# Key logits ahead of the FFN, masks ahead of the roundings, attention's products ahead of the quantised turns, and 64-row value products on row tiles

**Profiler page.** How to read it: one execution, slowest core, us unless ns; L and a number is a source line. 1 busy time by engine, 2 the same in 40 slices (tenths; PEclk the granted TensorE clock), 3 DMA queues, 4 the chain that set the end, 5 groups by cost and what they waited for, 6 DMA issues and landing times.

```text
span 251.4 us, 5123 instructions
## 1 busy us (share of the span) xinstructions
PE 217.6 (87%) x1774; PEld 178.5 (71%) x1774; DVE 173.1 (69%) x519; ACT 132.5 (53%) x308; POOL 68.5 (27%) x103
## 2 busy tenths in 40 slices
PE   0788996959999999989899898998998999989641
PEld 0225774459999999877778777977887779788521
DVE  5899997689969835723648479298395593774881
ACT  1664462034755604686757548466666494575120
POOL 7777816000641211010114032050050130300440
PEclk9999999989999999999999999999999999999975
DMA  5899999600000006000000000100100101001012
GB/s 148 257 251 268 209 215 219 119 2 3 1 1 3 0 10 118 0 0 3 0 4 1 24 23 0 47 0 0 47 0 6 41 0 47 3 3 47 3 29 66
DMA packets 11448, 13.93 MB, mean 55 GB/s; under 512 B 3367, under 2 KB 9928, under 8 KB 11048
## 3 DMA queue, kind: packets, MB, share of 16 engines
q1 hardware_dynamic: 9734, 11.53, 20.1%
q0 software_dynamic: 864, 1.77, 2.9%
q10 hardware_dynamic: 834, 0.42, 0.7%
HBM read 10.53 MB, written 2.36 MB: 51 GB/s over the span
## 4 chain that ended last, share of the span: by engine, by line
PE 52%; ACT 14%; DMA 11%; SPq 7%; DVE 7%; issue 6%; POOL 0%; DVEq 0%; ACTq 0%; POOLq 0%
PE bank L1264 14%; PE banks L1264 12%; DMA xp<-in_x_dram 11%; PE bank L1158 8%; PE bank L1258 7%; SPq L354 4%; PE bank L1451 4%; ACT arena L563 4%; PE bank L1461 3%; ACT arena L560 3%; ACT arena L559 2%; PE banks L1456 2%; SPq L393 2%; SPq L361 1%; DVE arena L966 1%
## 5 line engine op out<-in xcount | busy, mean ns | idle before, releaser
L1158 PE MATMUL bank<-ident,arena 128*128 128x128 f32 (+1 forms) x158 | 21.4, 274 | 4.3 <-DVE arena L831 2.9
L1264 PE MATMUL bank<-wvoT_a,arena 128*128 128x192 f32 x94 | 23.8, 335 | 0.0
L1264 PE MATMUL bank<-wvoT_b,arena 65*128 65x192 f32 x94 | 23.0, 325 | 0.0
L1158 PEld LDWEIGHTS bank<-ident,arena 128*128 128x128 f32 (+1 forms) x158 | 17.7, 132 | 6.5 <-issue 4.6
L1258 PE MATMUL bank<-wfT,arena 128*128 128x192 f32 x128 | 22.0, 327 | 0.1
L1001 DVE TENSOR_TENSOR rows<-bank,rows 128x384 f32 (+1 forms) x6 | 3.3, 558 | 27.2 <-PE bank L1264 27.2
L697 POOL TENSOR_SCALAR arena<-arena 128x3 f32<-128x3 f32 x6 | 1.2, 198 | 75.0 <-DVE arena L1009 75.0
L1258 PEld LDWEIGHTS bank<-wfT,arena 128*128 128x128 f32 x128 | 20.6, 190 | 0.2 <-issue 0.2
L1264 PE MATMUL banks<-bdk,arena 128*128 128x128 f32 x144 | 19.4, 280 | 1.0 <-ACT arena L563 0.8
L656 POOL DMA_INDIRECT rows<-in_L_txt_wte_dram,idx x18 | 17.6, 977 | 5.3 <-issue 5.3
L1264 PEld LDWEIGHTS banks<-bdk,arena 128*128 128x128 f32 x144 | 17.3, 192 | 2.4 <-issue 2.0
(11 more groups left out here) (277 smaller groups left out, 542.2 us busy)
## 6 DMA issues: line engine op xcount, KB each, us to landing
arena<-n_L_tok_proj_weight_dram SPq DMA_DIRECT2D x6, 480.0 KB, 5.6
xp<-in_x_dram SPq DMA_DIRECT2D x6, 432.0 KB, 24.1
out_dram<-rows SPq DMA_DIRECT2D x7, 192.0 KB
out_dram<-rows SPq DMA_DIRECT2D x9, 96.0 KB
xp<-in_x_dram SPq DMA_DIRECT2D x2, 408.0 KB, 21.9
rows<-arena SPq DMA_DIRECT2D x8, 96.0 KB, 3.2
wval<-in_L_txt_W_val_dram SPq DMA_DIRECT2D x1, 384.0 KB, 6.0
wp<-in_L_txt_W_proj_dram SPq DMA_DIRECT2D x1, 384.0 KB, 10.4
```

Of the source, the lines that this page charges most:

```text
L1158: return nc.tensor.transpose(dst, src, idt[lo:lo + n, lo:lo + n])
L1264: ins = nc.tensor.matmul(dst, a, b, start=(n == 0), stop=(n == len(pairs) - 1))
```

**Starting point.**

| what | value |
|---|---|
| time, median of 3 runs | 253.28 us (252.3 to 256.08) |
| profiled execution: time, span | 253.17 us, 251.4 us |
| TensorE busy over the span | 217.6 us (87%) |
| VectorE, ScalarE, GpSimd busy | 173.1 us (69%), 132.5 us (53%), 68.5 us (27%) |
| mean granted TensorE clock | 0.975 |
| 173.61 to 190.65 us, one period of the loop: PE, DVE, ACT, POOL busy | 16.17, 11.29, 10.80, 3.55 us |
| TensorE's waits for `qT_b` (L577), 139 to 224.5 us | 4.3 us in 5 waits, longest 0.9 |

**Task.**

```python
h = concat([tokenise_patches(x),            # (16, 64, 192), layer norm over 3840, product
            text_trace(x_txt)], axis=1)     # (16, 128, 192), a linear chain through 8 traces
# attention with 12 heads of 16, features of 32
q, k, v = split(layernorm(h) @ qkv_w.T)
f(z) = exp(z @ rand_matrix - 0.5 * sum(z * z)) * M ** -0.5    # z = q * sq or k * sq
attn = f(q) @ f(k).T;  attn = attn / max(sum(abs(attn)), EPS)
h = h + (attn @ v) @ proj_w.T + proj_b
# FFN on 8-bit integers
xi = clip(round(layernorm(h) / 0.02), -128, 127)
h = h + (xi @ weight_t) * 0.0002 + bias
```

**Change tried.** Four things are changed in the loop:

- TensorE does the logits of key tiles 0 and 1 of the next pair at the end of a step, between the quantised turns and the FFN, where they were the first work of the following step.
- TensorE does attention's products ahead of the quantised turns.
- VectorE does `mask_products` ahead of `quantise`.
- The value products of tiles 0 and 2 over the last 64 columns use the two halves of TensorE's rows: tile 0 with partitions 0 to 63, tile 2 with partitions 64 to 127, for which a second copy of the weights (`wvT_hi`) is made once. Tile 1 stays as it was.

```diff
@@ -443,6 +444,8 @@
                 else:
                     if n == 1:
                         nc.scalar.copy(wqkT_b[DB:2 * DB, :], bank[n % 2][0:DB, 0:cols])
+                    if n == 3:
+                        nc.scalar.copy(wvT_hi[DB:2 * DB, :], bank[n % 2][0:DB, 0:D])
                     nc.scalar.copy(dst, bank[n % 2][0:parts, 0:cols]).then_inc(wt_evac, 1)
 
 
@@ -1031,10 +1034,10 @@
                     nc.vector.tensor_scalar(q8[:, 0:3 * D], xn2, MAGIC - 128.0, MAGIC, ALU.max,
                                             ALU.subtract).then_inc(q8_ready, 1)
 
+                if on[1]:
+                    mask_products(s)
                 if on[2]:
                     quantise()
-                if on[1]:
-                    mask_products(s)
                 if on[0] and more(s):
                     normalise_pair(s + 1)
                 if on[1]:
@@ -1401,8 +1404,7 @@
                 second = on == (True, True, False)
                 def key_logits(*tiles):
                     for t in tiles:
-                        if not (second and t < 2):
-                            pe.wait_ge(exp_done, 6 * s - 6 + t - 1)
+                        pe.wait_ge(exp_done, 6 * s - 6 + t - 1)
                         key_tile(t)
 
                 def query_logits(*groups):
@@ -1414,10 +1416,10 @@
                     pe.wait_ge(bd_ready, 1)
                     pe.wait_ge(ident_ready, 2)
                     pe.wait_ge(ffnw_ready, 1)
-                if on[1]:
-                    pe.wait_ge(k_squared, 3 * s)
-                    pe.wait_ge(q_split, 3 * s)
-                    key_logits(0, 1)
+                    pe.wait_ge(k_squared, 3)
+                    pe.wait_ge(q_split, 3)
+                    for t in range(2):
+                        key_tile(t)
                 if on[2]:
                     pe.wait_ge(o_ready, s - 1)
                     pe.wait_ge(kvm_ready, s - 1)
@@ -1474,20 +1476,16 @@
                         pe.wait_ge(tx_evac, PAIRS - 1)
                     else:
                         pe.wait_ge(rows_freed, freed(s, on, "v") - 1)
-                    for t in range(3):
-                        ins = accumulate(bank[t // 2][:, (t % 2) * D:(t % 2 + 1) * D],
-                                         [(rows_of(xT_a, t), wvoT_a[:, 0:D]),
-                                          (rows_of(xT_b[0:DB + 1, :], t), wvoT_b[:, 0:D])])
-                    ins.then_inc(v_mm, 1)
+                    accumulate(bank[0][:, D:2 * D], [(rows_of(xT_a, 1), wvoT_a[:, 0:D]),
+                                                     (rows_of(xT_b[0:DB + 1, :], 1), wvoT_b[:, 0:D])])
+                    for n, t in enumerate((0, 2)):
+                        nc.tensor.matmul(bank[n][:, 0:D], rows_of(xT_a, t), wvoT_a[:, 0:D], start=True, stop=False)
+                    nc.tensor.matmul(bank[0][:, 0:D], rows_of(xT_b[0:DB, :], 0), wvoT_b[0:DB, 0:D],
+                                     start=False, stop=True)
+                    nc.tensor.matmul(bank[1][:, 0:D], rows_of(xT_b[DB:2 * DB, :], 2), wvT_hi[DB:2 * DB, :],
+                                     start=False, stop=True).then_inc(v_mm, 1)
                     if first:
                         text_rows(PAIRS - 1)
-                if on[2]:
-                    pe.wait_ge(q8_ready, s - 1)
-                    pe.wait_ge(b7_evac, freed(s, on, "ffn") - 1)
-                    b7 = bank[7][:, :].bitcast(BF16)
-                    for t in range(3):
-                        ins = quantised_tile(t, q8[:, t * D:(t + 1) * D + 1], b7, b7[:, PT:2 * PT])
-                    ins.then_inc(ct_mm, 1)
                 if on[1]:
                     pe.wait_ge(kvm_ready, s)
                     pe.wait_ge(exp_done, 6 * s)
@@ -1497,7 +1495,19 @@
                     attend_texts()
                     attend_patches()
                 if on[2]:
-
+                    pe.wait_ge(q8_ready, s - 1)
+                    pe.wait_ge(b7_evac, freed(s, on, "ffn") - 1)
+                    b7 = bank[7][:, :].bitcast(BF16)
+                    for t in range(3):
+                        ins = quantised_tile(t, q8[:, t * D:(t + 1) * D + 1], b7, b7[:, PT:2 * PT])
+                    ins.then_inc(ct_mm, 1)
+                if on[1]:
+                    pe.wait_ge(k_squared, 3 * s + 3)
+                    pe.wait_ge(q_split, 3 * s + 3)
+                    for t in range(2):
+                        pe.wait_ge(exp_done, 6 * s + t - 1)
+                        key_tile(t)
+                if on[2]:
                     pe.wait_ge(b7_evac, freed(s, on, "ffn"))
                     pe.wait_ge(rows_freed, freed(s, on, "ffn") - 1)
                     for t in range(3):
@@ -1505,11 +1515,6 @@
                     ins.then_inc(ffn_mm, 1)
             steps(pe, step)
 
-            pe.wait_ge(k_squared, 3 * PAIRS)
-            pe.wait_ge(q_split, 3 * PAIRS)
-            for t in range(2):
-                pe.wait_ge(exp_done, 6 * LAST + t - 1)
-                key_tile(t)
             pe.wait_ge(o_ready, AHEAD + 1)
             pe.wait_ge(kvm_ready, AHEAD + 1)
             pe.wait_ge(b7_evac, PAIRS + 2 * AHEAD)
```

More of the change, by code:

```diff
@@ L78, in early_fusion_embed @@
         wqkT_a, wqkT_b = sb("wqkT_a", [DA, G * 128]), sb("wqkT_b", [2 * DB, G * 128])
+        wvT_hi = sb("wvT_hi", [2 * DB, D])
         wvoT_a, wvoT_b = sb("wvoT_a", [DA, 2 * D]), sb("wvoT_b", [DB + 1, 2 * D])
```

**After the run.** Faster: a run takes 2.5% less time than it did.

| | before | after |
|---|---|---|
| median time | 253.24 us (252.3 to 256.08, 4 runs) | 246.8 us (245.06 to 247.72, 4 runs) |
| profiled execution: time, span | 253.17 us, 251.4 us | 246.34 us, 244.6 us |
| TensorE busy over the span | 217.6 us (87%) | 216.6 us (89%) |
| one period of the loop | 17.04 us | 15.75 us |
| TensorE busy in it | 16.17 us | all of it |

The ratio is 0.9747, with a 95% interval of 0.971 to 0.9785: the change makes the kernel 2.5% faster.

What follows compares the result with a forecast made beforehand. TensorE, together with a cycle through ScalarE, was taken to bound the loop. Six periods 1.15 us shorter make 6.9 us, the first steps about 0.2: 253.3 - 7.1 = 246.2 us, range 244.3 to 249.3.

Steps and rivals of the forecast that it cites:

- the cycle through ScalarE falls to 15.46 us: In the loop, FFN, sums, ScalarE, FFN takes 17.04 us less the 1.58 us of key logits put into the wait.
- TensorE's own work: In a loop period, 17.04 us less the 0.87 us wait ahead of the FFN: 16.17 us, then 15.84 with row tiles.
- One product of 0.33 us goes: In the value products, four passes side by side take as long as two one after another, saving 0.33 us a period.
- about 0.35 us sooner: VectorE ends the attention rows about 0.35 us sooner, as masks and attention products come earlier; before, 0.93 us after FFN start.
- up to 0.1 us of waiting: At the turns of the attention rows, now right after the 0.68 us FFN, TensorE still waits 0.0 to 0.1 us for VectorE.
- 1.15 us in each of six periods: A loop period falls to about 15.9 us, 1.15 less; six periods, including the one into the tail, make 6.9 us.
- The 0.2 us for the first steps: The first steps add about 0.2 us of gain to that of the six periods.
- The strongest way to the other side: ScalarE or VectorE hand on as late as before; the wait only moves to the attention rows' turns: 251 us.

Runs made afterwards that it cites:

- no row tiles: The kernel after with the value products of tiles 0 and 2 over the last 64 columns one after another again; 247.4 us, ratio 0.977.
- pairs early: The kernel after with the two pairs of 64-row value products moved up right behind the sums of queries and keys; 246.99 us, ratio 0.9755.

**Why the prediction was right, and which terms were off.**

**The cause.** The prediction was 246.2 us, the time 246.8. The main cause of the gain is that the key logits of the next pair fill TensorE's wait ahead of the FFN. Before, TensorE stood idle for 0.87 us of a period of 17.04 us until ScalarE had copied the quantised rows, and then did 1.58 us of key logits that needed nothing from the FFN. With that move alone, in the kernel before, the time was 247.09 us, a ratio of 0.9798 (0.9737 to 0.9858), and the period 16.04 us. With all of the change but that move it was 253.07 us, a ratio of 1.0025 (0.999 to 1.0061), and the period 17.10 us with a wait of 0.94 us; over four periods that kernel and the one before took 68.30 and 68.29 us. What the other three changes add to the move shows in the traces (16.04 to 15.75 us a period) and not in the times (247.09 and 246.8 us).

**The two bounds of the period.** The step "the cycle through ScalarE falls to 15.46 us, so that TensorE's own work becomes the bound" held: in the kernel after TensorE is busy for the whole period of 15.75 us, and ScalarE's last copy ends 0.35 us ahead of the FFN (at 171.26, with the FFN at 171.61), 15.40 us after the FFN before it. Work of 1.4 us was moved and about 1.0 us gained, because a wait can't give back more than it holds and what TensorE loses around it.

**What a wait costs beside itself.** The prediction took TensorE's own work to be the period less the idle time, 16.17 us. With the move alone the period was 16.04, so 0.13 us less: passes also go faster when nothing interrupts them. Between the start of the FFN and what follows it there were 0.66 us before (173.61 to 174.27) and 0.55 with the move alone, and the attention products took 1.21 us up to the key logits, where they took 1.29 us up to the wait. Against these 0.19 us the turns of the attention rows, which now follow the FFN, took 0.71 us where they took 0.65.

**The row tiles: the term that was mis-sized.** "One product of 0.33 us goes" was forecast for every period; 0.13 us went (a period of 15.88 us with the products in a row, 15.75 with the pairs). The passes of a pair do run side by side, but from the first pair to the second it took 0.26 us, and from the second to the attention products 0.26 us again, where full passes follow each other every 0.16 us. The accounts close: 0.33 us of passes went; the four full passes ahead of the pairs took 0.75 us where four take 0.65; the step from pair to pair took 0.10 us more than a pass; the step to the attention products took 0.10 us too much as well, but so it did with the products in a row (0.42 us for the last two passes instead of 0.33). That leaves 0.33 - 0.10 - 0.10 = 0.13 us.

The rate was read from the last sums of queries and keys, four 64-row passes in 0.49 us, which stand behind four long passes of the same shape, and even these took 0.42 us up to the next group (184.37 to 184.79). With the value pairs moved behind those, a pair took 0.17 us, and the value products 1.82 us in place of 2.03.

The Trainium skill says under "TensorEngine Tiling (Array Packing)", Key Properties, that changing the tiling mode drains TensorE; the trace agrees, in that the weight loads of the first pair (168.12) and of the attention products (168.65) each stood 0.23 us idle for nothing that the profile shows, at two places where the shape of the tiles changes. It is not so at every change: none of the weight loads shows such idle time where half-column products are followed by full tiles (166.62 and 169.87), though the first two value passes there took 0.43 us instead of 0.33. How much of the first 0.26 us is the change and how much is the loading of weights behind passes of only 0.16 us was not taken apart.

**The order of masks, turns and attention products.** The prediction gave it only the task of having the attention rows ready, and estimated that they end about 0.35 us sooner. Against the start of the FFN they ended 0.80 us sooner: 0.13 us after it, where it was 0.93. With the key logits alone moved it was 0.42 us, so 0.51 of the 0.80 us came from that move, because the logits put off the FFN by more than the wait that they fill; the rest came from doing the attention products ahead of the turns. In all three kernels the rows ended 3.07 to 3.09 us after the attention products began. The new order of the masks was not run alone. With the old order and the key logits moved the masks ended at 183.86, 0.24 us ahead of the attention products but 0.23 us behind the start of the turns (183.63), to which the products were to move up; so, as I estimate from these rows, the products would have waited for them.

The order is worth 16.04 - 15.88 = 0.16 us a period, without the row tiles, which the prediction had not counted. Little of that is in the products that changed places: the bf16 turns take 0.35 us up to the key logits where they took 0.47 up to the attention products, but the value products, now ahead of the attention products, take 2.16 us in place of 2.06, so value products, turns and attention products together take 3.72 us in place of 3.74. The rest is behind them: the key logits take 1.39 us in place of 1.44, the FFN 0.51 in place of 0.55 and the turns of the attention rows 0.66 in place of 0.71. Whether the last two follow from the rows being ready sooner is not shown; with the value pairs moved up these two took 0.59 and 0.70 us, although the rows were ready as early. In the last period of the loop the order saves more, since TensorE no longer waits 0.4 us for the masks.

**The sum.** TensorE's own work of 16.17 us less 0.13 (the surroundings of the wait), 0.16 (the order) and 0.13 (the row tiles) is the measured 15.75 us; the prediction had 16.17 less 0.33 for the row tiles alone, 15.84, and up to 0.1 us of waiting. 1.15 us in each of six periods were forecast, and five gave 6.22 us together (85.11 - 78.89). The sixth, with its logits in front of the first FFN and out of the tail, gave 1.27 - 0.29 = 0.98 us: 1.27 us behind the sixth FFN, less what the first FFN came later (0.69 us) beyond the 0.40 us by which the program already ran later. The 0.2 us for the first steps were wrong: from the first sums to the third it took 28.95 us before (101.56 to 130.51) and 28.98 after (101.93 to 130.91), because there ScalarE and then VectorE end last. The errors of the row tiles (too much) and of the order and the wait's surroundings (too little) cancelled; that the total came within 0.6 us is partly luck.

**The strongest way to the other side** was that the wait would only move to the turns of the attention rows, at 251 us. With the logits alone moved, at most 0.1 us a period was found there, and in the kernel after none.

**What to carry to other kernels.**

Where the bounding engine waits in every step for another one, look for work of the next step that needs neither the wait nor its result, and put it there; the gain is the wait plus a little around it, and changes that only shorten the same engine's work ahead of that wait gain nothing until it is filled (here a ratio of 1.0025). Once it is filled, do not count on a further saving in full: here 0.21 us saved on the value products by another order made the period only 0.07 us shorter, and in the last period nothing, as the masks then ended last. Products on row tiles belong next to other products of the same tiling; read their rate from a place with the same neighbours.

**What the runs showed of the hardware.**

- Two 64-row products of 192 columns in different halves of the rows run side by side (both start at 168.13), but a pass of such a pair took 0.17 us between others of its kind and 0.26 us where the tiling had just changed; the full passes ahead of the pairs took 0.10 us longer besides.
- The same six bf16 turns took 0.47 us when full-tile products stood before them and attention products on half the columns behind, and 0.35 us the other way round; two passes of value products took 0.42 us ahead of those attention products and 0.33 ahead of full-tile work. What stands next to a group is part of its price. A sum over the neighbours tells whether anything is gained: here the two nearly cancel (3.74 and 3.72 us with the attention products).
- The part before the loop varies far more than a period. The first sums of queries and keys began at 100.21 us (all but the key logits; the key logits alone), 101.56 (before), 101.93 (after) and 103.61 us (no row tiles; pairs early), 3.4 us apart, although the change touches that part only with one small copy. The granted clock of the first 60 us explains part of it at most: it was 0.97 before, 0.97 without row tiles, 0.94 with the pairs early, and 1.00 in the other three, of which the kernel after began 1.7 us later than the two others. From the start of the first sums to the end of the span the traces took 149.8 us (before), 150.1 (all but the key logits), 144.7 (the key logits alone), 143.3 (no row tiles), 142.7 (after) and 142.1 us (pairs early), in the order of their periods. The times of one kernel spread as much (245.43 to 248.66 us for the one without row tiles), which is why 0.13 us a period could be read from a trace and not from times.
